# Gathers that add into the residual tile by DMA, in place of buffers and VectorE adds

**Profiler page.** One profiled execution on the slowest core, in us unless ns is written; L12 is line 12 of the kernel. 1 busy time (PEld: TensorE's weight loads), 2 busy tenths in 40 slices (PEclk: granted clock), 3 DMA queues, 4 the chain that ended last, 5 costly groups with the idle time before them and its releaser, 6 DMA issues.

```text
span 2356.9 us, 29256 instructions
## 1 busy us (share of the span) xinstructions
PE 1952.4 (83%) x9662; PEld 1261.5 (54%) x9662; DVE 1372.6 (58%) x2774; ACT 1080.8 (46%) x1892; POOL 982.4 (42%) x1146
## 2 busy tenths in 40 slices
PE   5999999899999989998998999899828646446475
PEld 3665666466556646655665665566418623233253
DVE  5566756766675666567566656755414455555533
ACT  1454555545455555555554555555503324434411
POOL 4331444335244433525443252544133466665214
PEclk9999999999999999999999999999959857767788
DMA  1000000000000000000000000000237511111023
GB/s 49 1 1 5 1 12 8 5 6 12 8 1 12 8 5 4 12 9 1 12 7 5 3 12 5 1 8 12 73 105 214 167 34 33 32 27 32 12 69 103
DMA packets 89998, 66.24 MB, mean 28 GB/s; under 512 B 11437, under 2 KB 82106, under 8 KB 89850
## 3 DMA queue, kind: packets, MB, share of 16 engines
q1 hardware_dynamic: 72154, 39.25, 5.8%
q0 software_dynamic: 10496, 21.58, 3.1%
q10 hardware_dynamic: 7200, 3.54, 0.5%
HBM read 35.80 MB, written 28.53 MB: 27 GB/s over the span
## 4 chain that ended last, share of the span: by engine, by line
PE 64%; DVE 17%; issue 7%; POOL 4%; SPq 3%; DMA 2%; ACT 2%; POOLq 1%; DVEq 0%; ACTq 0%
PE ring L957 10%; PE acc L997 9%; PE ring L980 8%; PE ring L986 5%; PE ring L985 5%; PE ring L984 5%; PE ring L960 4%; DVE negmax L1387 3%; PE misc L895 2%; DVE rot_a L1378 1%; PE acc L1160 1%; DVE rot_b L1379 1%; SPq L492 1%; PE ring L1135 1%; DMA yk<-ys,slots 1%
## 5 line engine op out<-in xcount | busy, mean ns | idle before, releaser
L1387 DVE TENSOR_REDUCE negmax<-ring 128x1 f32<-128x512 f32 x1024 | 693.7, 688 | 399.9 <-PE ring L957 250.9
L736 ACT ACTIVATE probs<-ring 128x512 f32<-128x512 f32 x1024 | 603.8, 597 | 524.9 <-PE ring L986 384.0
L957 PE MATMUL ring<-kmask,qrep 96*128 96x512 f32 x1024 | 462.1, 451 | 45.2 <-DVE negmax L1387 43.6
L980 PE MATMUL ring<-qrep,kmask 128*128 128x512 f32 x1024 | 416.1, 407 | 10.3 <-ACT probs L736 9.1
L957 PEld LDWEIGHTS ring<-kmask,qrep 96*128 96x128 f32 x1024 | 193.7, 189 | 335.4 <-DVE negmax L1387 191.4
L997 PE MATMUL acc<-probs,vext 128*16 128x512 f32 x2048 | 273.1, 605 | 1.2 <-ACT probs L736 1.2
L563 POOL TENSOR_TENSOR pool_spare<-neghalf 128x1 f32<-128x1 f32 x64 | 12.4, 193 | 571.0 <-ACT krep L729 570.8
L608 POOL TENSOR_TENSOR rot_a<-rot_a,rot_b 128x512 f32<-128x512 f32 x128 | 163.3, 1276 | 200.2 <-DVE rot_b L1379 199.3
L980 PEld LDWEIGHTS ring<-qrep,kmask 128*128 128x128 f32 x1024 | 194.9, 191 | 70.1 <-ACT probs L736 14.1
L613 POOL TENSOR_TENSOR u_lo<-rot_a,u_hi 128x512 fp32r<-128x512 f32 x128 | 164.4, 1284 | 98.0 <-ACT u_hi L741 98.0
L960 PE MATMUL ring<-pos_hi,u_hi 128*128 128x512 f32 x512 | 204.4, 399 | 0.0
(11 more groups left out here) (292 smaller groups left out, 2882.7 us busy)
## 6 DMA issues: line engine op xcount, KB each, us to landing
ys<-y_tm SPq DMA_DIRECT2D x40, 256.0 KB, 2.7
zin<-xs SPq DMA_DIRECT2D x120, 64.0 KB, 2.1
zin<-xs SPq DMA_DIRECT2D x40, 66.0 KB, 1.9
zin<-xs ACTq DMA_DIRECT2D x40, 64.0 KB, 2.3
xs<-zeros SPq DMA_DIRECT2D x33, 64.0 KB, 1.5
x_in<-in_x SPq DMA_DIRECT2D x8, 256.0 KB, 2.8
xs<-xk,slots POOLq DMA_INDIRECT x128, 2.3
yk<-ys,slots POOLq DMA_INDIRECT x128, 2.6
```

Source lines behind the costliest of these rows:

```text
L736: act.activation(probs[:, i % 8, :], ring2[:, i % 2, :], ACT.Exp, scale=float(HD) ** -0.5).then_inc(ring2_free, 1)
L957: ins = pe.matmul(ring1[:, r % 2, :], qrep[0:96, g % 3, t * P:(t + 1) * P], kmask[0:96, HG * (g % 3) + h, :], start=True, stop=not rel(g))
L980: ins = pe.matmul(ring2[:, r % 2, :], kmask[:, HG * (g % 3) + h, at_keys], qrep[:, g % 3, :], start=True, stop=not rel(g))
L1387: dve.tensor_reduce(negmax[:, g % 2, t, h:h + 1], ring1[:, r % 2, :], AX.X, ALU.max, negate=True).then_inc(ring1_free, 1)
```

**Timings so far.**

| | before |
|---|---|
| time, median of 3 | 2357.82 us |
| profiled execution: time / span | 2358.7 / 2356.9 us |
| mean granted TensorE clock | 0.926 |
| busy: PE / DVE / ACT / POOL | 83% / 58% / 46% / 42% |
| 2010 to 2050 us, busy: PE / DVE / ACT / POOL | 19.1 / 22.8 / 13.7 / 24.7 us of 40 |

**Computes.**

```python
# first layer, mixture of experts
scores, idx = jax.lax.top_k(jax.nn.sigmoid(x2 @ sel_w), 4)
gate = (one_hot(idx, 32) * scores[..., None]).sum(-2)
h = relu(einsum('bsd,edh->bseh', x2, keys))
moe_out = einsum('bseh,ehd,bse->bsd', h, values, gate)
x1 = src + moe_out                     # the sum that the change moves
# second layer, per sequence
z = layernorm(x1);  zz = layernorm(z)  # attention and experts read these
attn = laplacian(q @ k.T / T + bias);  out = x1 + z-branches(attn @ v, shared and routed experts)
```

**Change tried.** Each gather adds its rows into `acc_all` (`compute_op=ALU.add`) instead of writing them to `yk`. The order of a round's gathers changes so that the tile varies fastest, and each gather waits until the one before it on the same tile has landed, by one semaphore for each tile. VectorE's four adds, the wait for them, the semaphore `yk_used` and the wait of the gathers for free buffers go; VectorE waits for the four tiles' semaphores. The number of gathers and the bytes they read stay.

```diff
@@ GpSimd
                 if what == "gather":
                     if n == 0:
                         pool.wait_ge(slots_ready, r + 1)
-                        if r >= 2:
-                            pool.wait_ge(yk_used, r - 1)
+                    t, k = n % TT, n // TT
+                    if r or k:
+                        pool.wait_ge(gathered[t], 16 * (TOPK * r + k))
+                    c = t * TOPK + k
                     pool.indirect_dma_start(
-                        yk[:, b, n // TOPK, n % TOPK, :], None, ys0, bass.IndirectOffsetOnAxis(slots0[:, r, n:n + 1], 0),
-                        ).then_inc(gathered[b], 16)
+                        acc_all[:, r, t, :], None, ys0, bass.IndirectOffsetOnAxis(slots0[:, r, c:c + 1], 0),
+                        compute_op=ALU.add).then_inc(gathered[t], 16)
@@ VectorE
                 if what == "x1":
-                    dve.wait_ge(gathered[b], TT * TOPK * 16 * (r // 2 + 1))
-                    for k in range(TOPK):
-                        ins = dve.tensor_tensor(acc_all[:, r, :, :], acc_all[:, r, :, :], yk[:, b, :, k, :], ALU.add)
-                        if k < TOPK - 1:
-                            after(ins)
-                    ins.then_inc(yk_used, 1)
-                    dve.wait_ge(yk_used, r + 1)
+                    for t in range(TT):
+                        dve.wait_ge(gathered[t], 16 * TOPK * (r + 1))
```

More of the change, by code:

```diff
@@ L338, in build @@
         y_ready = sem("y_ready")
-        gathered = [sem(f"gathered{i}") for i in range(2)]
+        gathered = [sem(f"gathered{t}") for t in range(TT)]
         yk_used = sem("yk_used")
```

**Effect.** Change in run time: +0.35%.

| | before | after |
|---|---|---|
| time, median | 2357.95 us | 2365.89 us |
| ratio, 95% interval | 1 | 1.0035, 1.0025 to 1.0044 |
| profiled span | 2356.9 us | 2363.3 us |
| busy DVE / POOL | 1372.6 / 982.4 us | 1354.0 / 1055.2 us |

The account below looks back on a forecast made before the run. VectorE was taken to bound a steady round from the landing on, and the landing to bound VectorE. Seven rounds' 8.5 us and the first's 1 us, about 9 us less a little for GpSimd waits, gave 2350 us, between 2337 and 2376.

Parts of the forecast that it names:

- the issue of a gather keeps its 1.09 us: On GpSimd, issuing an adding gather was to take the 1.09 us of a plain one.
- the first round gains about 1 us: First round, without a polynomial: 2.9 us saved less about 2 us for longer landing and waits, 1 us.
- a later round gains about 1.2 us: Seven rounds after the first were to gain 1.2 us each, 8.5 us together.
- the old chain: Steady round's waits: GpSimd's scatters, last gather, its landing, VectorE's adds and queue up to the scaling, from which TensorE starts.
- a little: Extra waits on GpSimd were to take a little off the gain of about 9 us.
- caps the gain of a round near 1.5 us: VectorE's polynomial started at 2015.26 but needs ScalarE's square, ended 2013.72; a steady round can gain about 1.5 us.
- the landing grows by about 1 us: An adding gather was to land perhaps 1 us later than a plain one's 2.57 to 2.85 us, reading its target.
- the wait for the gather before on the tile rarely binds: On GpSimd, four issues with 0.3 us gaps make 5.5 us, so this wait should rarely bind.
- The sum of the gain, 9 us: Second layer's eight rounds: 8.5 us from seven rounds plus 1 us from the first, about 9 us.
- The other side: Adding gathers cost GpSimd or queue much more, adding 5 us a round: 2380 us; slower by over 0.5% had chance 0.25.

**Why the prediction was wrong, and where it was right.**

The kernel was forecast at 2350 us, faster by 8 us, and took 2365.89 us, slower by 8 us. The main cause is GpSimd's time: a gather that adds holds it 1.65 us in the mean, a plain one 1.09, and there are 128 of them. With the add taken out of the gathers and everything else of the change kept (the sum is then left out), the kernel took 2344.71 us, 0.9947 of the time before; the changed kernel takes 1.0035 of it. So the adding gathers cost about 21 us, and taking the adds off VectorE gives back only about 12. In the traces of these two kernels 17.9 us of the difference lie ahead of round 1's statistics (the first work on a round's finished sum), where GpSimd issues gathers that VectorE waits for; 5.3 lie in the six later rounds.

- That the issue of a gather keeps its 1.09 us: this step failed. The mean of a plain gather was carried over to an adding one, though the landing was given a surcharge. Measured: 0.95 against 1.55 us for the usual one, in every kernel that adds. The Trainium skill, DMA: Bandwidth & Descriptors, section "SWDGE vs HWDGE vs iDMA", states that an accumulating DMA can only be issued from GpSimd and that GpSimd computes the descriptors of such DMAs in software. The trace agrees with the second part so far as it shows more packets together with the longer issue (144 instead of 32 a gather, worked out from 112 more and from 10496 packets over 328 transfers, if these are alike). That the descriptors are what takes the time was not tested.
- That the first round gains about 1 us: it lost 7.0 us. All 16 gathers stand there in front of VectorE: 9.0 us more from the first to the last start, 0.9 us more from the last start until VectorE goes on, 2.9 us less of adds. Round 1 lost 3.3 us more. With plain gathers and VectorE's adds kept in these two rounds, and adding gathers only behind them, the kernel took 2352.79 us, 0.9987 of before.
- That a later round gains about 1.2 us: with plain writes and no adds it gained 43.25 less 41.89, 1.4 us; with adding gathers only 0.5 us. Before the change GpSimd had idle time in these rounds: near 2010 us it stood 5.7 us ahead of the scatters and 4.4 us ahead of the power (the step that turns the statistics into the norm's scale). In the changed kernel the first wait is gone and the second is 0.4 us. The 9.7 us between them took in the 9.6 us that 16 gathers add, and with them the room is used up: the chain that bounded a round ran through the landing, VectorE, TensorE and ScalarE, and now stays on GpSimd's queue for all but 8.7 us of a round. The forecast followed the old chain and gave GpSimd's queue only "a little".
- That the polynomial (VectorE's next work behind the landing) can start only when ScalarE's square of its input is done, which caps the gain of a round near 1.5 us: right. With plain writes VectorE waited for that square in six of the seven rounds that have the polynomial, and in the first still for the landing. The 1.5 us was the room of one round; over seven it is 0.8 to 1.6 us, 1.2 in the mean.
- That the landing grows by about 1 us: 0.7 us, near enough. That the wait for the gather before on the tile rarely binds: right, it showed no idle time at all.
- The sum of the gain, 9 us, was close to what the adds are worth (0.53% or 12 us with plain writes). The term that was missed is GpSimd's issue, put at no surcharge in the forecast. The other side was told with 1 us more of issue, 3 us more of landing and 2380 us; the true surcharges were 0.6 and 0.7 us, and the issue should have been the base case's open term, since no row before showed an adding gather.

What each factor costs, ratios to the kernel before:

| | plain gathers | adding gathers |
|---|---|---|
| four adds of work on VectorE | 1 | 1.0132 |
| no adds on VectorE | 0.9947 | 1.0035 |

The surcharge of adding is 1.3% where VectorE's adds remain and 0.9% where they are gone; the adds are worth 0.5% with plain and 1.0% with adding gathers. Three of the four kernels have the new order of the gathers, the kernel before the old; the order costs nothing, as the run with adding gathers only from the third round on shows, whose first two rounds have the new order and the old times (24.92 and 36.92 us against 24.94 and 36.91). An elementwise instruction of about the same 0.6 us behind each plain gather gave 2373.8 us with plain landings, so GpSimd's time alone is enough for the loss in the first two rounds. In the later ones that filler also disturbed VectorE and the power, so it does not say how the 0.9 us between a later round with plain and with adding gathers (41.89 and 42.78 us) divides between issue and landing. An estimate from the changed kernel's rows: GpSimd stands 0.4 us ahead of the power, so a shorter landing could bring the power, and with it the next gathers, at most 0.4 us forward; the rest would be issue. Not tested.

The changed kernel is also 2.0 us shorter behind the last statistics than the kernel before (52.83 and 54.79 us), and this hides part of the loss. Of the other kernels only the one with the filler shows it (53.11 us; the others 54.63 to 54.91). The granted clock goes with it: 0.79 and 0.77 in the 12 us from 8 us behind the last statistics, against 0.66 to 0.69 in the four others. What made it rise sooner stays open.

**What to carry to other kernels.**

Folding an add into an indirect DMA moved work from VectorE to GpSimd here: 16 gathers took 9.6 us more to issue, to save 2.9 us of VectorE. Before such a move, look for a burst in which other engines wait for the issuing engine, and price that burst apart from the steady rounds; a surcharge that a round's idle time absorbs is paid in full there. Where the steady rounds do gain, use the new form only in them: here that turned 0.35% slower into about 0.1% faster (0.9976 to 0.9998 of the time before).

**What the runs showed of the hardware.**

- An adding indirect gather of 128 rows of 512 bytes: 1.55 us on GpSimd against 0.95, 3.3 us to landing against 2.6, and 112 more packets for the same bytes.
- The record of such a gather overlaps the next instruction. The kernel after, GpSimd's timeline:

```profile
1912.66 1.55 POOL L660 DMA_INDIRECT acc_all<-ys,slots  x1 [0.30 <-issue]
1913.64 1.86 POOL L671 TENSOR_TENSOR xe<-z,rows 128x512 f32<-128x512 f32 x1
```

The elementwise instruction starts 0.98 us into the gather, as behind a plain one of 0.95 us, but takes 1.86 instead of 1.28 us, and an iota 0.77 instead of 0.18: the 0.6 us appear again in the record of the next instruction. The Trainium skill, Perfetto Trace Analysis, section "DMA Instruction — SWDGE (GPSIMD)", states that the record ends when the last DSP has written its descriptors and not when the data has moved; the 1.55 us of the record beside the 3.3 us of the landing agree.
- A 128x384 elementwise instruction on GpSimd beside VectorE's polynomial (128x1280) slowed both in four rounds: 1.49 to 1.87 and 1.67 us on VectorE, 0.53 to 1.52 us on GpSimd. In two others it took 1.02 us and VectorE kept its 1.49. The power on GpSimd beside the same polynomial did not (2.84 us, with 1.49 us on VectorE).
